# Macaron FFN, mixer, FFN in one launch: three slots of the first FFN routed early, W2 loaded by expert, mixer weights made later, the last pair and the last affine step shared with VectorE

## The chip, the cores and the metric

The kernel is one launch on one core of a Trainium2 chip. The metric is the time of that launch in device microseconds (us), as the median of three runs. All inputs come from HBM and the output goes back there. Everything is float32, and TensorE's products are either plain float32 or split into a high and a low part of the type fp32r.

## The reference

The input is `x` of shape (2, 1024, 128). Three layers follow, each after a layer norm without parameters, each added to `x`:

```
x = x + 0.5 * ffn(layernorm(x))
x = x + mamba(layernorm(x))
x = x + 0.5 * ffn(layernorm(x))

ffn(x):                                 # same weights both times; 8 experts, hidden width 512
    w = softmax(x @ Wg + bg);  keep the two largest, divided by (their sum + 1e-8)  -> cw
    for e in range(8):
        out += cw[:, e] * (gelu(x @ W1[e] + b1[e]) @ W2[e] + b2[e])
    return layernorm(out) * gamma + beta
mamba(x):                               # inner width 256, 16 states, convolution of 4 taps
    x, z = split(x @ in_proj);  x = silu(conv(x) + conv_b)
    dt_low, B, C = split(x @ x_proj);   dt = softplus(dt_low @ dt_proj + dt_bias)
    h_t = exp(dt_t * A) * h_(t-1) + dt_t * B_t * x_t;   y_t = sum over states of h_t * C_t
    return ((y + D * x) * silu(z)) @ out_proj
```

Every expert is computed for every token; the two chosen ones differ from the rest only in that their weight is not zero.

## The kernel before, in words

**Units and slots.** The 2048 tokens are five units: two of 256 tokens, then three of 512 (`UNITS`). The work of the two FFNs is nine slots (`SLOTS`): slots 0 to 4 are the first FFN of units 0 to 4 (slots 0 and 1 have 256 tokens), slot 5 is the second FFN of units 0 and 1 together, slots 6, 7 and 8 that of units 2, 3 and 4. Between the two FFNs of a unit lies its mixer (`FRONT_AT`: from the norm to dt; then 16 "pairs"; `AFTER_AT`: the output projection).

**Steps and ticks.** A slot has 64 steps in 16 ticks of 4. Its quarters hold two experts each: 8 steps of W1 (three products of 128 columns by the slot's tokens, L1072 to L1074, then a Gelu on ScalarE, L882), then 8 steps of W2 (L1108). PSUM has three banks for this (`work`), so TensorE can be at most three uses ahead of the Gelus (`bank_free`, L1046), and the second and third use after a quarter's end wait for VectorE's weighting of its two experts (`gate`, L705). GpSimd adds the weighted outputs (L559, L562).

**The order of everything else** is written in tables: for each piece of work, the slot and step at which each of its parts stands in each engine's program. Every engine runs its program in order, so a part whose input is late holds up all that stands behind it on that engine. `PRE_AT` places the routing of a slot, in the slot before: norm (VectorE, L624 and L628), rstd (GpSimd, L505 to L510), apply (ScalarE, L887), turn (TensorE, L1124), x_hi (ScalarE, L902), split (VectorE, L644), logits (TensorE, 12 products for 512 tokens, L1132 to L1134), top (VectorE, L654 to L659), exp (ScalarE, L907), rest (VectorE, L668 to L698), turn_cw (TensorE, L1141), cw_copy (ScalarE, L913), spread (the DMA queue: the mixing weights go to DRAM and come back spread over the partitions, two experts at a time, L425 and L432). The slots in `GAP` do the same between two slots. All of turn, logits, turn_cw, the output norm and the mixer's front share one PSUM bank, `bank`, in program order. `OUT_AT` places the end of an FFN: turn, norm, rstd, apply, affine (the latter three passes on GpSimd, L571 to L575).

**A pair** is one of the 16 states of one unit, for both halves of the inner width: two decays on ScalarE (L997), two products and two scans on VectorE (L759 to L775), one product with C on VectorE (L780), one on GpSimd (L522) and two additions on GpSimd (L535, L537). `PAIR_TICKS` says in which tick of which slot each of the 80 pairs stands. Before pair 0 of a unit come softplus (ScalarE, L977 to L983, and VectorE, L732 to L738) and `dtu` (VectorE, L745); after its last one, GpSimd gates both halves (L543, L545).

**The start.** SyncE issues unit 0, the small vectors, all eight W1, all eight W2, the mixer's weights and the other units, and waits only then for slot 0's mixing weights. VectorE's program runs: slot 0's norm, the split of W1 in eight pieces with slot 0's routing in between, the mixer's weights (L808 to L817: a wait for all of them, wz, the 1024-wide wx, gamma and beta halved), and then the first gates.

ScalarE needs a table for Gelu, another for Exp, others for Silu and Sigmoid; each change of function between them is an `ACT_TABLE_LOAD`.

## Time and profile before

| what | us |
|---|---|
| median of three runs | 641.19 (639.46, 641.19, 641.90) |
| the profiled execution | 640.33 |
| its span, first to last instruction | 638.5 |
| TensorE busy in the span | 523.0 (82%) |
| ScalarE | 460.9 (72%) |
| VectorE | 442.5 (69%) |
| GpSimd | 411.9 (65%) |
| granted TensorE clock, mean | 0.921 |

The profiled execution took 1.8 us more than its span, and 0.9 us less than the median. Busy time is time in which an engine has an instruction in hand; no engine is busy throughout, so the time is set by chains of waits that go from engine to engine, and the shares above don't say where. A stage is therefore read by its own window, and in it by what each instruction waited for.

### The profile page before, as it was taken

What the parts mean: (1) busy time and instruction counts of PE and PEld (TensorE: products, weight loads), DVE (VectorE), ACT (ScalarE), POOL (GpSimd) and SP (SyncE); (2) the same over time, 40 slices, a digit from 0 to 9 for tenths busy, and PEclk for the clock granted to TensorE, in tenths of its full rate; (3) what the DMA queues carried; (4) which work ended last, traced back from release to release, by engine and by line L of the source; (5) the groups of instructions that cost most, each with busy time, mean ns of one, the idle gap of its engine ahead of it and who ended that gap; (6) DMA issues with size and microseconds to landing.
All of it is one profiled execution on the core that took longest, in us unless ns stands there. A gap on an engine that the chain in (4) does not pass through costs nothing.

```text
span 638.5 us, 7335 instructions
## 1 busy us (share of the span) xinstructions
PE 523.0 (82%) x1903; PEld 335.1 (52%) x1903; DVE 442.5 (69%) x921; ACT 460.9 (72%) x723; POOL 411.9 (65%) x491
## 2 busy tenths in 40 slices
PE   2599868988997898976978896968994899959991
PEld 1598657555554445634635554525662655646650
DVE  3833049497978479898799998999997598531011
ACT  1556698989895898877998897857984688345430
POOL 1064116696698455999867897786999389911424
PEclk9889978999998998997998996977998699959997
DMA  8711022435254243434334333543343045003010
GB/s 240 201 34 43 20 85 77 113 69 109 55 159 65 45 135 100 132 103 114 81 104 126 100 106 99 127 109 99 100 149 99 19 148 148 1 1 101 8 43 16
DMA packets 39863, 58.75 MB, mean 92 GB/s; under 512 B 3383, under 2 KB 22517, under 8 KB 39821
## 3 DMA queue, kind: packets, MB, share of 16 engines
q1 hardware_dynamic: 39260, 58.14, 33.7%
q8 instruction: 15, 0.25, 0.1%
q14 instruction: 28, 0.22, 0.1%
q10 hardware_dynamic: 560, 0.15, 0.1%
HBM read 56.84 MB, written 1.44 MB: 91 GB/s over the span
## 4 chain that ended last, share of the span: by engine, by line
PE 34%; ACT 23%; POOL 17%; DVE 13%; issue 9%; SPq 3%; DMA 1%; POOLq 0%; DVEq 0%; ACTq 0%
PE work L1108 13%; ACT decay L997 5%; ACT hid L882 5%; PE work L1072 4%; PE work L1074 4%; PE work L1073 4%; POOL y_acc L537 3%; POOL seen_p L522 3%; POOL y_acc L535 3%; DVE state L770 2%; DVE drive L775 2%; ACT L997 2%; ACT L882 2%; PE bank L1165 2%; POOL acc L562 2%
## 5 line engine op out<-in xcount | busy, mean ns | idle before, releaser
L1108 PE MATMUL work<-hid,w 128*128 128x512 f32 (+1 forms) x576 | 239.0, 561 | 10.9 <-ACT hid L882 10.9
L882 ACT ACTIVATE hid<-work,cols 128x512 f32<-128x512 f32 (+1 forms) x288 | 176.0, 642 | 54.9 <-PE work L1074 52.8
L1108 PEld LDWEIGHTS work<-hid,w 128*128 128x128 f32 x576 | 110.6, 197 | 104.2 <-issue 79.1
L1072 PE MATMUL work<-x_hi,w_hi 128*128 128x512 f32 (+1 forms) x288 | 129.9, 451 | 28.1 <-ACT hid L882 15.9
L1073 PE MATMUL work<-x_lo,w_hi 128*128 128x512 f32 (+1 forms) x288 | 112.2, 389 | 0.0
L1074 PE MATMUL work<-x_hi,w_lo 128*128 128x512 f32 (+1 forms) x288 | 111.9, 388 | 0.0
L705 DVE SCALAR_TENSOR_TENSOR gated<-work,cols,cwB 128x512 f32<-128x512 f32 (+1 forms) x72 | 48.7, 686 | 88.9 <-PE work L1108 88.5
L562 POOL TENSOR_TENSOR acc<-acc,gated 128x512 f32<-128x512 f32 (+1 forms) x54 | 63.6, 1177 | 64.9 <-DVE gated L705 62.8
L522 POOL TENSOR_TENSOR seen_p<-state,bc 128x512 f32<-128x512 f32 (+1 forms) x80 | 84.9, 1062 | 21.2 <-DVE state L770 18.7
L997 ACT ACTIVATE decay<-dt,a_neg 128x512 f32<-128x512 f32 (+1 forms) x160 | 87.2, 624 | 2.7 <-DVE dt L738 2.4
L1072 PEld LDWEIGHTS work<-x_hi,w_hi 128*128 128x128 f32 x288 | 58.5, 203 | 58.1 <-ACT hid L882 25.8
L535 POOL TENSOR_TENSOR y_acc<-y_acc,seen 128x512 f32<-128x512 f32 (+1 forms) x75 | 80.5, 1074 | 10.9 <-DVE seen L780 10.2
L537 POOL TENSOR_TENSOR y_acc<-y_acc,seen_p 128x512 f32<-128x512 f32 (+1 forms) x75 | 81.5, 1086 | 0.0
L1073 PEld LDWEIGHTS work<-x_lo,w_hi 128*128 128x128 f32 x288 | 59.0, 205 | 12.6 <-issue 5.3
L1074 PEld LDWEIGHTS work<-x_hi,w_lo 128*128 128x128 f32 x288 | 58.6, 203 | 11.0
L770 DVE TENSOR_TENSOR_SCAN state<-decay,carry,drive 128x512 f32<-128x512 f32 (+1 forms) x48 | 52.5, 1093 | 0.0
L775 DVE TENSOR_TENSOR_SCAN drive<-decay,carry,drive 128x512 f32<-128x512 f32 (+1 forms) x48 | 52.1, 1085 | 0.0
L759 DVE TENSOR_TENSOR drive<-dtu,bc 128x512 f32<-128x512 f32 (+1 forms) x80 | 46.6, 583 | 3.1 <-DMA bc<-bc_scratch 2.7
L780 DVE TENSOR_TENSOR seen<-drive,bc 128x512 f32<-128x512 f32 (+1 forms) x80 | 46.3, 579 | 3.6 <-issue 0.2
L882 ACT ACT_TABLE_LOAD x36 | 46.2, 1283 | 0.6
L762 DVE TENSOR_TENSOR drive<-dtu,bc 128x512 f32<-128x512 f32 (+1 forms) x80 | 46.6, 583 | 0.0
L521 POOL COPY carry<-state 128x1 f32<-128x1 f32 x48 | 8.9, 186 | 52.1 <-DVE state L770 48.8
(141 smaller groups left out, 665.7 us busy)
## 6 DMA issues: line engine op xcount, KB each, us to landing
bc<-bc_scratch SPq DMA_DIRECT2D x48, 512.0 KB, 5.0
cwB<-gate_scratch SPq DMA_DIRECT2D x28, 512.0 KB, 4.2
bc<-bc_scratch SPq DMA_DIRECT2D x32, 256.0 KB, 5.0
decay<-in_L_ffn_W SPq DMA_DIRECT2D x8, 256.0 KB, 4.6
w<-in_L_ffn_W SPq DMA_DIRECT2D x8, 256.0 KB, 5.7
cwB<-gate_scratch SPq DMA_DIRECT2D x8, 256.0 KB, 3.5
...
```

The source lines that it names most:

```text
L522: g.tensor_tensor(seen_p[:, 0:w], state[:, q % 2, 0:w], bc[:, q % BCR, 1, 0:w], ALU.mult).then_inc(seen_p_made, 1)
L535: g.tensor_tensor(y_acc[:, 0, 0:w], first[:, 0, 0:w], seen[:, q % 2, 0:w], ALU.add).then_inc(added0, 1)
L537: g.tensor_tensor(y_acc[:, 1, 0:w], first[:, 1, 0:w], seen_p[:, 0:w], ALU.add).then_inc(added1, 1)
L562: g.tensor_tensor(acc[:, 0:w], acc[:, 0:w], gated[:, e % 2, 0:w], ALU.add).then_inc(acc_added, 1)
L770: v.tensor_tensor_scan(state[:, q % 2, 0:w], d1, a1, first[1], ALU.mult, ALU.add).then_inc(scanned1, 1)
L775: v.tensor_tensor_scan(a0, d0, a0, first[0], ALU.mult, ALU.add).then_inc(scanned0, 1)
L882: s.activation(hid[:, e % 2 * M + m, 0:w], work[use % WB][:, 0:w], ACT.Gelu, bias=b1_col[:, e * M + m:e * M + m + 1]).then_inc(gelu_done, 1)
L997: s.activation(decay[:, i % DEC, 0:w], dt[:, u % 2, h, 0:w], ACT.Exp, scale=a_neg[:, h, n:n + 1]).then_inc(decay_made, 1)
L1072: t_.matmul(dst, hi_w, hi_x, start=True, stop=False)
L1073: t_.matmul(dst, hi_w, lo_x, start=False, stop=False)
L1074: return t_.matmul(dst, lo_w, hi_x, start=False, stop=True)
L1108: last = t_.matmul(work[use % WB][:, 0:w], w2[:, e, m, :], hid[:, e % 2 * M + m, 0:w], start=m == 0, stop=m == M - 1)
```

## The change

Six things, in the order of the words of the title and then the tables:

1. Slots 2, 3 and 4 (`KEPT`) are routed in slot 0 rather than in the slot before each. The order of routing becomes 0, 2, 3, 4, 1, 5, ... (`ROUTED`, `nth`). Slot 1's routing stays in slot 0. Since the normalised, turned and split input doesn't fit in the buffers so long, apply, turn, x_hi and split are done a second time shortly before the slot (`AGAIN_AT`). The mixing weights wait in DRAM, which has a buffer for each slot now, and the first spread is at `LOAD_AT`.
2. W2 has a semaphore for each expert, and the loads come in another order: W1 and W2 of the first experts, unit 2, the rest of W1, W2 of experts 2 and 3; everything else (`load_rest`: W2 of 4 to 7, units 3, 4 and 1, the mixer's weights) is issued behind slot 0's mixing weights. The norms of the first FFN's slots stand at their own steps rather than together at step 24 of slot 0.
3. The mixer's weights are made at step 43 of slot 0 (`SETUP_AT`), on VectorE and, for A, on ScalarE.
4. For pair 79, the last, VectorE does the product with C of half 1, its addition and its gate; GpSimd keeps half 0.
5. For the last slot, the three affine passes are cut in two: tiles 0 and 1 on GpSimd, tiles 2 and 3 on VectorE; the output is stored in two pieces.
6. The tables have other numbers: one pair goes from slot 1 to slot 3 and one from slot 5 to slot 7; softplus stands at step 39 rather than 36 (unit 0) and at 39 rather than 38 (unit 2) (`FRONT_AT`, sp); some gates and output steps move.

```diff
-PAIR_TICKS = {1: (10, 13, 14, 15),
+PAIR_TICKS = {1: (10, 13, 14),
...
-              5: (1, 2, 3, 6, 6, 8, 9, 10, 12, 12, 13, 13, 14, 15, 15),
+              5: (2, 3, 6, 6, 8, 9, 10, 12, 12, 12, 13, 14, 15, 15),
...
-              7: (2, 3, 6, 7, 8, 11, 12, 15)}
+              7: (1, 2, 3, 7, 7, 8, 11, 12, 15)}
...
 PRE = ("norm", "rstd", "apply", "turn", "x_hi", "split", "logits", "top", "exp", "rest", "turn_cw", "cw_copy", "spread")
-PRE_AT = {1: (40, 40, 43, 45, 46, 51, 53, 57, 59, 59, 61, 63, 60),
-          2: (21, 24, 23, 36, 36, 42, 47, 50, 47, 54, 59, 59, 62),
-          3: (23, 35, 26, 35, 35, 35, 40, 46, 44, 54, 58, 62, 62),
-          4: (13, 14, 25, 33, 33, 29, 38, 41, 47, 50, 54, 54, 57),
...
+PRE_AT = {1: (0, (38, 37, 41, 43, 43, 45, 47, 49, 46, 53, 55, 55, 57)),
+          2: (0, (4, 4, 8, 10, 10, 12, 14, 16, 19, 20, 22, 22, 28)),
+          3: (0, (18, 18, 22, 24, 24, 26, 28, 30, 33, 34, 36, 36, 38)),
+          4: (0, (25, 25, 29, 31, 31, 33, 35, 37, 40, 40, 42, 42, 44)),
...
+KEPT = (2, 3, 4)
+
+SETUP_AT = 43
+AGAIN = ("apply", "turn", "x_hi", "split")
+AGAIN_AT = {2: (0, (63, 63, 63, 63)),
+            3: (2, (29, 35, 35, 35)),
+            4: (3, (23, 33, 33, 29))}
+
+LOAD_AT = {2: 51, 3: 55, 4: 56}
...
+            load_w1((0, 1))
+            load_w2((0, 1))
+            load_w1((2, 3))
+            load_x(2)
+            load_w1((4, 5, 6, 7))
+            load_w2((2, 3))
+
+            def load_rest():
+                load_w2((4, 5))
+                load_x(3)
+                load_w2((6, 7))
+                load_x(4)
+                load_x(1)
+                sp.dma_start(win_in, in_w).then_inc(ld_mamba, 16)
...
                     if k in GAP:
                         store_gates(k)
                         spread(k, 0)
+                    if k == 0:
+                        load_rest()
...
+                if q == NQ - 1:
+
+                    wait(dve, added1, q)
+                    dve.wait_ge(scanned1, q + 1)
+                    v.tensor_tensor(seen_p[:, 0:w], state[:, q % 2, 0:w], bc[:, q % BCR, 1, 0:w], ALU.mult).then_inc(seen_p_made, 1)
+                    dve.wait_ge(seen_p_made, q + 1)
+                    v.tensor_tensor(y_acc[:, 1, 0:w], y_acc[:, 1, 0:w], seen_p[:, 0:w], ALU.add).then_inc(added1, 1)
+                    dve.wait_ge(added1, q + 1)
+                    dve.wait_ge(z_silu, 2 * u + 2)
+                    v.tensor_tensor(zs[:, u % 2, 1, 0:w], zs[:, u % 2, 1, 0:w], y_acc[:, 1, 0:w], ALU.mult).then_inc(y_gated, 1)
...
+            def last_affine():
+                k, half = K - 1, tiles(K - 1) // 2
+                dve.wait_ge(applied_o, k + 1)
...
+                v.tensor_tensor(o, o, gb, ALU.mult).then_inc(affine_v, 1)
+                dve.wait_ge(affine_v, 1)
+                v.tensor_tensor(o, o, bb, ALU.add).then_inc(affine_v, 1)
+                dve.wait_ge(affine_v, 2)
+                v.tensor_tensor(x, x, o, ALU.add).then_inc(ffn_added_v, 1)
...
+                        if k == 0 and step == SETUP_AT:
+                            mixer_setup()
...
+            def again_turn(k):
+                pe.wait_ge(applied_g, KEPT.index(k) + 1)
+                bank_use(x_lo_made_g, KEPT.index(k) + 1)
+                for j in range(tiles(k)):
+                    last = t_.transpose(bank[:, j * P:(j + 1) * P], xn[:, j, :], ident[:, :])
+                last.then_inc(x_turned_g, 1)
```

What the numbers of `PRE_AT` do is seen best in the programs themselves. First TensorE in slot 0, from the first W2 on; `hid` is the Gelu's output, `work` the PSUM banks of the experts, `bank` the shared one, `x3` three such instructions. Before:

```order
L1074 MATMUL work<-x_hi,w_lo 128x256
L1108 MATMUL work<-hid,w 128x256 x8
L1072 MATMUL work<-x_hi,w_hi 128x256
L1073 MATMUL work<-x_lo,w_hi 128x256
L1074 MATMUL work<-x_hi,w_lo 128x256
```

And now (the product with the gate matrix comes four times, of which the first and part of the second are shown; the last W2 of the quarter follows them):

```order
L1187 MATMUL work<-x_hi,w_lo 128x256
L1224 MATMUL work<-hid,w 128x256 x3
L1240 MATMUL bank<-ident,xn 128x128 x4
L1224 MATMUL work<-hid,w 128x256 x4
L1255 MATMUL bank<-wg_hi,x_hi 128x8
L1256 MATMUL bank<-wg_lo,x_hi 128x8
L1257 MATMUL bank<-wg_hi,x_lo 128x8
L1255 MATMUL bank<-wg_hi,x_hi 128x8
```

The turn of slot 2's normalised input stands inside the first eight W2 products, and its logits ahead of the last of them.

ScalarE in slot 0, from the second expert's Gelus on. Before:

```order
L882 ACTIVATE hid<-work,cols 128x256 x3
L1044 ACT_TABLE_LOAD
L1044 ACTIVATE a_neg<-a_neg 128x32
L1046 ACTIVATE a_neg<-a_neg 128x32
L882 ACT_TABLE_LOAD
L882 ACTIVATE hid<-work,cols 128x256 x15
```

And now:

```order
L979 ACTIVATE xn<-xs,f_nm,f_rs 128x128 x4
L1010 ACTIVATE x_hi<-bank 128x512
L974 ACTIVATE hid<-work,cols 128x256 x4
L1015 ACT_TABLE_LOAD
L1015 ACTIVATE ex<-sh 128x32
L974 ACT_TABLE_LOAD
L974 ACTIVATE hid<-work,cols 128x256 x3
L1021 ACTIVATE cwT<-bank 8x512
L979 ACTIVATE xn<-xs,f_nm,f_rs 128x128 x4
L974 ACTIVATE hid<-work,cols 128x256
L1010 ACTIVATE x_hi<-bank 128x512
L979 ACTIVATE xn<-xs,f_nm,f_rs 128x128 x4
```

Between the Gelus of one quarter there are now an Exp with two table loads, a copy and two norms of four tiles.

VectorE in slot 0, around the making of the mixer's weights. Before, it stands between the last split of W1 and the first gates:

```order
L620 TENSOR_TENSOR w_lo<-decay,w_hi 128x512
L618 CAST wz_hi<-state 128x256
L620 TENSOR_TENSOR wz_lo<-state,wz_hi 128x256
L811 TENSOR_TENSOR y_acc<-state,bc 128x1024
L618 CAST wx_hi<-y_acc 128x1024
L620 TENSOR_TENSOR wx_lo<-y_acc,wx_hi 128x1024
L816 TENSOR_SCALAR gamma_h<-gamma_h 128x128
L817 TENSOR_SCALAR beta_h<-beta_h 128x128
L705 SCALAR_TENSOR_TENSOR gated<-work,cols,cwB 128x256 x2
```

And now it stands between the end of slot 4's routing (`cw`) and slot 1's split, the gates of experts 4 and 5 and slot 1's top:

```order
L765 TENSOR_TENSOR cw<-num,den 128x32
L679 CAST wz_hi<-state 128x256
L681 TENSOR_TENSOR wz_lo<-state,wz_hi 128x256
L889 TENSOR_TENSOR y_acc<-state,bc 128x1024
L679 CAST wx_hi<-y_acc 128x1024
L681 TENSOR_TENSOR wx_lo<-y_acc,wx_hi 128x1024
L894 TENSOR_SCALAR gamma_h<-gamma_h 128x128
L895 TENSOR_SCALAR beta_h<-beta_h 128x128
L705 TENSOR_TENSOR x_lo<-bank,x_hi 128x256
L772 SCALAR_TENSOR_TENSOR gated<-work,cols,cwB 128x256 x2
L721 TENSOR_TENSOR lg<-bank,bg_sb 128x16
```

It has moved from ahead of the first gates to ahead of the fifth.

## Rows read from the trace of the kernel before

**Rows 1.** Slots 0 to 3: span; busy PE, PEld, DVE, ACT, POOL; clock, DMA, GB/s.

```profile
14.90:54.00 39.10, 31.95 (x173) 29.10 (x174) 24.16 (x91) 21.79 (x46) 10.56 (x22) 0.91 0.38 104
54.00:106.20 52.20, 41.14 (x225) 34.41 (x223) 20.72 (x60) 41.26 (x81) 15.16 (x29) 0.90 0.19 52
106.20:173.20 67.00, 61.18 (x233) 37.60 (x231) 52.09 (x135) 60.95 (x104) 47.50 (x80) 1.00 0.38 88
173.20:255.10 81.90, 70.52 (x237) 41.48 (x235) 61.67 (x147) 68.16 (x104) 55.81 (x85) 0.96 0.42 104
```

**Rows 2.** Timeline of TensorE, slot 0: start, us, instruction, [idle before <-releaser].

```profile
21.91 3.61 PE L1108 MATMUL work<-hid,w 128*128 128x256 f32 x16
...
31.39 0.58 PE L1072 MATMUL work<-x_hi,w_hi 128*128 128x256 f32 x1 [5.52 <-DVE gated L705]
```

**Rows 3.** Timeline of VectorE, slot 0.

```profile
23.70 0.69 DVE L620 TENSOR_TENSOR w_lo<-decay,w_hi 128x512 fp32r<-128x512 f32 x1
25.92 0.29 DVE L618 CAST wz_hi<-state 128x256 fp32r<-128x256 f32 x1 [1.53 <-DMA wout_sb<-in_L_attn_out_proj_w]
...
34.66 0.84 DVE L624 BATCH_NORM_STATS2 f_st<-xs 128x6 f32<-128x128 f32 x4
35.54 0.38 DVE L628 BATCH_NORM_AGGREGATE f_mv<-f_st 128x2 f32<-128x6 f32 x4
```

**Rows 4.** Timeline of GpSimd, slot 0: first and last of the four of one rstd.

```profile
34.32 0.24 POOL L505 TENSOR_SCALAR f_rs<-f_mv 128x4 f32<-128x4 f32 x1
...
36.08 0.20 POOL L510 TENSOR_TENSOR f_nm<-f_nm,f_rs 128x4 f32<-128x4 f32 x1
```

**Rows 5.** Timeline of ScalarE: slot 0, and a norm of four tiles in slot 3.

```profile
16.46 1.28 ACT L882 ACT_TABLE_LOAD   x1
17.76 1.21 ACT L882 ACTIVATE hid<-work,cols 128x256 f32<-128x256 f32 x3
...
196.23 1.65 ACT L887 ACTIVATE xm<-xs,m_nm,m_rs 128x128 f32<-128x128 f32 x4 [2.32 <-POOL m_nm L510]
```

**Rows 6.** Timeline of TensorE: logits, first and last of twelve products; four transposes.

```profile
94.21 0.36 PE L1132 MATMUL bank<-wg_hi,x_hi 128*128 128x8 f32 x1
...
95.54 0.25 PE L1134 MATMUL bank<-wg_hi,x_lo 128*128 128x8 f32 x1
...
104.20 0.60 PE L1141 MATMUL bank<-ident,cw 128*8 128x128 f32 x4
```

**Rows 7.** Timeline of TensorE and ScalarE, slot 1.

```profile
88.42 2.07 PE L1108 MATMUL work<-hid,w 128*128 128x256 f32 x4 [5.63 <-ACT hid L882]
...
96.77 0.23 ACT L907 ACTIVATE ex<-sh 128x32 f32<-128x32 f32 x1 [2.26 <-DVE sh L659]
...
98.84 0.39 PE L1072 MATMUL work<-x_hi,w_hi 128*128 128x256 f32 x1 [1.88 <-ACT hid L882]
```

**Rows 8.** Busy time and granted clock of a stretch in slot 0.

```profile
28.50:35.30 6.80, 3.91 (x18) 3.91 (x19) 6.59 (x31) 3.20 (x6) 2.92 (x8) 0.50 0.27 83
```

**Rows 9.** Chain that ended last, end of slot 3.

```profile
240.34 0.43 DVE same L668
...
245.91 0.71 DVE dtu L745
...
251.26 1.28 POOL y_acc L535
```

**Rows 10.** Timeline of VectorE, slot 5: the gate that releases TensorE.

```profile
359.28 0.74 DVE L705 SCALAR_TENSOR_TENSOR gated<-work,cols,cwB 128x512 f32<-128x512 f32 x1
```

**Rows 11.** Timeline of GpSimd and VectorE, end of slot 4.

```profile
333.48 2.18 POOL L535 TENSOR_TENSOR y_acc<-y_acc,seen 128x512 f32<-128x512 f32 x1 [0.27 <-DVE seen L780]
...
334.64 2.10 DVE L735 SCALAR_TENSOR_TENSOR sp_b<-sp_a,sp_b 128x1024 f32<-128x1024 f32 x1
```

**Rows 12.** Timeline of GpSimd and the DMA queue, the end.

```profile
631.86 1.26 POOL L571 TENSOR_TENSOR on<-on,gamma_h 128x512 f32<-128x512 f32 x1 [1.62 <-ACT on L887]
...
635.83 0.39 SPq L464 DMA_DIRECT2D out<-xs  x1
```

More of the change, by code:

```diff
@@ L600, in _ @@
                         adds(k, step)
-                        if k == 0 and step == M * FIRST_NORMS:
-                            for i in range(1, K):
-                                if not second(i):
-                                    pre_rstd(i)
                         for u, _ in front_steps(k, step, ("rstd",)):
@@ L853, in _ @@
                         for i, name in pre_steps(k, step, ("norm", "split", "top", "rest")):
[L854 removed]
+                            if name == "norm":
                                 pre_norm(i)
@@ L1048, in _ @@
                             cw_copy(k)
+                        for i, name in again_steps(k, step, ("apply", "x_hi")):
+                            if name == "apply":
+                                again_apply(i)
+                            else:
+                                again_high(i)
                         for u, name in front_steps(k, step, ("apply", "xm_hi", "x0", "x1", "z0", "z1", "low", "dtr0", "dtr1", "sp")):
```

256 lines of the change are left out of this document (155 added, 101 removed), and 10 rows, old and new, of tables (FRONT_AT, PAIR_TICKS, PRE_AT).

## The prediction

> **What bounds the kernel now.** I read the windows by slot first: no engine fills its slot, TensorE comes nearest (61.2 of 67.0 us in slot 2), and slot 0 is the emptiest, with 32.0 us of TensorE, 24.2 of VectorE and 21.8 of ScalarE in 39.1 us [rows 1]. Then the chain of waits: in slots 1 to 3 it runs through the shared PSUM bank from TensorE to ScalarE and back, with VectorE's routing in it at the end of slot 3, from where the pairs on GpSimd carry it on [rows 9]. Then the timelines, for what ended each long wait. In slot 0 TensorE stands 5.52 us at the start of the second quarter, until the first gate [rows 2]; VectorE was done with W1's splits at 24.39, waited 1.53 us for the last weight of the mixer, and made the mixer's weights until the gates at some 30.9 [rows 3]. The clock was at its lower level, 1.2 GHz (0.50), from 28.5 to 35.3, behind that wait [rows 8].
>
> **The change, part by part.** I add everything to the profiled execution's own time, 640.33 us, which lies 0.9 under the median. What differs from it by under 0.5% (3.2 us) this measurement can hardly tell from no change.
>
> *Slot 0: routing of three more slots.* Prices for one slot of 512 tokens: norm 1.26 us on VectorE [rows 3]; rstd 1.96 on GpSimd [rows 4]; apply 1.65 on ScalarE and each change of table 1.28 [rows 5]; turn and turn_cw 0.6 each and twelve logits products 1.6 at the full clock on TensorE [rows 6]; split about 0.7 (as the 0.69 of W1's low part [rows 3]) and the 18 small steps of top and rest about 4.2 where nothing else slows them. Engine time alone would fit. But the engines take the parts in order, so I walk the hops. Times are those of the trace; up to 21.9 nothing differs.
>
> First quarter. The norm of slot 2 (step 4) stands on VectorE behind all eight splits, so it runs from 24.4 to 25.7 and the rstd to 27.7. ScalarE's apply (step 8) ends at 29.3. The turn (step 10) stands behind three of eight W2 steps of 0.45 (3.61 us for eight [rows 2]), so TensorE waits there from 23.3 to 29.3. Turn, x_hi and split end at 30.6, 31.2, 31.9. Four W2 steps, part at the low clock, the logits (1.6) and one more W2 step follow: the second quarter starts at 35.0. Before, it could go on at 31.4 less the one use of 0.4 done ahead, 31.0. The old stall goes (slot 0's mixing weights no longer queue behind the loads, so the first gate would be free at 27), but **the stall is replaced by a longer one: +4.0**.
>
> Second quarter, from 35.0. ScalarE has four Gelus of 0.40, a table load, Exp, a table load, three Gelus, the copy, a norm of four tiles, a Gelu, x_hi and another norm, one after another: 46.7. Slot 2's turn_cw waits for its weights at 40.8, slot 3's turn for its apply at 43.8; five W2 steps and the logits end at 47.6, the other three W2 steps at 48.9. Then slot 4's turn waits for slot 3's top, which stands behind the gate of that last W2 step: 50.3. The old quarter took 8.0 us (31.0 to 39.0); this one takes 15.3: **+7.3**.
>
> Third quarter, from 50.3. The Gelus stand behind x_hi and two table loads again; slot 3's weights are ready at 54.9, those of slot 4 at 60.6, since its Exp and a table load come after all eight Gelus; turn_cw, slot 1's turn and four W2 steps end at 64.2. The mixer's weights, 4.9 us, start at 60.6 and end at 65.5; only then slot 1's split, the gates of experts 4 and 5 and slot 1's top can run, and ScalarE returns to Gelu at 69.1. The fourth quarter's second use waits for gate 4; I put its start at 67.3: 17.0 us against 6.9, **+10.1**. So the moved setup isn't hidden either: it costs some 2 us of waiting here.
>
> Fourth quarter, from 67.3: eight Gelus from 69.1, W2 to 76.0, the repeated turn to 76.6. 9.3 against 8.1: +1.2. **Slot 0 in all: 54.0 becomes 76.6, +22.6.** Bounds: from below the engines' added work alone (TensorE 3 x 2.8 + 0.6 = 9 us, and half of the 27 us that ScalarE gets more), some +15; from above +28, if each of the new waits costs clock as the old one did [rows 8]. I add 1.7 for one more such half-speed stretch on the path: +24.3.
>
> *DMA.* The loads behind slot 0's weights are some 10 us of issuing on SyncE from about 23.5; the spread for experts 2 and 3 lands near 37 and its gate is at 46; units 3 and 4 land before 33, their norms stand at 36 and 41. W2 by expert removes no wait that the timeline shows. Zero; bounds 0 and +3, if a spread queues behind the weights.
>
> *Slot 1.* Routing of slot 2 leaves it, and softplus goes from step 36 to 39, behind the last Gelus of the quarter. TensorE's wait of 5.63 us for a Gelu behind softplus [rows 7] then turns into a wait at the next quarter, which ends when decays and one table load are done, about 93.8 in the old time; it ended at 98.8 before, since Exp for slot 2's routing (2.26 us of waiting) and the table came first [rows 7]. -5.0, and -1.6 for turn, turn_cw and the slower Gelus: **-6.6**. Bounds -4 and -9. The pair that leaves slot 1 was beside other work.
>
> *Slot 2.* TensorE is busy 61 of 67 us [rows 1], ScalarE as well, and the repeated part of slot 3's routing stays. The removed logits end in a wait for the same Gelus. Left: the copy and Exp, **-0.9**; bounds 0 and -4.
>
> *Slot 3.* The repeated apply no longer stands between the two halves of x: -1.6. Slot 4's rest, on VectorE from 240.3 until dtu can follow at 245.4 [rows 9], leaves the chain; against it, softplus at step 39 makes dt 1.3 later. The first sum on GpSimd (251.3 [rows 9]) also needs D * x from ScalarE, which comes behind the Gelus; it gets 3.3 earlier. **-4.9**; bounds -2 and -9. The pair that comes in from slot 1 fits in an idle stretch of 2.9 us of VectorE before softplus.
>
> *Slots 4 to 7.* Slot 5's early pair leaves VectorE, so the gate at 359.3 [rows 10] comes with its W2 (-1.8), and the decays at the slot's start are two fewer (-1.3): **-3**; bounds 0 and -4.5. In slot 7 the added pair meets engines busy for under three quarters of the time, while TensorE sets the pace: 0; bound +4. Pair 79 shared: GpSimd's gate of its last half ended 1 us before W2 did, so nothing before, and it pays for the added pair.
>
> *The end.* Three passes of 1.26 us [rows 12] become three of about 0.73 on GpSimd with VectorE beside them: -1.6 if both run freely. But where an addition on GpSimd met VectorE's softplus it took 2.18 us rather than 1.26, and VectorE's 2.10 [rows 11, 12]: the two wait for each other. Serially -0.4; I take -1.0. This is what the Trainium skill says in "SBUF — State Buffer", SBUF: two separate sides: VectorE, in an instruction with two SBUF inputs, and GpSimd share a pair of ports that one holds for a whole instruction; by that rule alone the end would give 0.5 rather than 1.6.
>
> Sum: 640.3 + 24.3 - 6.6 - 0.9 - 4.9 - 3.0 - 1.0 = 648.2. **Forecast 648 us.**
>
> A rule weighed: a table load takes 1.28 us and the next Gelu starts 0.02 us behind it [rows 5], so I count 1.28. The Trainium skill, "ScalarE: Activation LUTs", What ACT_TABLE_LOAD costs, adds a drain of about 1.38 us to each change. By it the six loads around the three added Exps would cost some 8 us more in slot 0; the rows here don't bear it out.
>
> **Rivals.**
> *The dense slots give back more than slot 0 takes (faster).* The routing that leaves slots 1 to 3 is small VectorE work that runs at up to 0.7 us a step beside GpSimd, as in rows 9, and it sits in the chain. If each of the three slots gave its low bound (-9, -4, -9), slots 5 to 7 gave -4.5, and slot 0 cost only +17: 640.3 + 17 - 26.5 - 1 = 630. Half way there, 635. It decides once slot 0 costs under 12 us or the rest gives over 27. For it: slot 0 is the only slot with room on all engines. Against it: there, each hop waits for one before it. Chance 0.23.
> *They cancel.* Slot 0 at +17 with the rest as forecast gives 641. Chance 0.15.
> *The clock falls with slot 0's waits.* Eight waits of 1 to 6 us there instead of one, and each half-speed stretch of 7 us costs up to 3 (as rows 8): two more give 654. Part of the slower side.
> *The added pair ends slot 7.* If GpSimd falls behind there, +4: 652. Likewise.
>
> **How the numbers follow.** My likeliest case and the two above it hold 0.62, cancelling 0.15, faster 0.23. The range leaves one in ten on each side: 634 (most of the faster case) to 657 (slot 0 at +28 with the clock, and the pair).
>
> **What would show it.** Right: slot 1's first W1 product starts near 77 rather than 54; TensorE waits about 6 us inside the first W2 for ScalarE's xn; the wait for the first gate is gone; slot 1 takes about 45.5 us, slot 3 about 77; VectorE has no small steps in slots 1 to 3; slot 8 is unchanged and the end about 1 us shorter. Wrong: slot 0 ends before 66, or slots 1 to 5 together take 35 us less; then the routing was worth more on the chain than I gave it.

## The result and the profile after

The changed kernel takes 662.12 us (median of four runs, 660.13 to 667.08) against 641.55 us for the kernel before: a ratio of 1.031, with a 95% interval of 1.027 to 1.036. The forecast was 648 us, in a range of 634 to 657: the sign is right, the size is not, and the time lies outside the range. The profiled run took 660.13 us, its span 658.3 against 638.5.

I cut both spans at TensorE's first W1 product of each slot, as the prediction did. These are the lengths in us (one profiled execution each):

| | start | 0 | 1 | 2 | 3 | 4 | 5 | 6 | 7 | 8 | end |
|---|---|---|---|---|---|---|---|---|---|---|---|
| before | 14.9 | 39.1 | 52.2 | 67.0 | 81.9 | 84.3 | 84.9 | 77.4 | 68.1 | 54.4 | 14.5 |
| after | 14.4 | 64.5 | 49.9 | 66.7 | 79.7 | 83.3 | 83.8 | 77.3 | 71.7 | 53.7 | 13.3 |
| difference | -0.5 | +25.4 | -2.3 | -0.3 | -2.2 | -1.0 | -1.1 | -0.1 | +3.6 | -0.7 | -1.2 |

The windows of the changed kernel for slots 0 to 3 and for slot 7 (columns as in [rows 1]):

```profile
14.38:78.90 64.52, 48.20 (x237) 40.84 (x238) 36.72 (x149) 35.56 (x73) 11.03 (x22) 0.84 0.24 68
78.90:128.82 49.92, 38.94 (x205) 32.59 (x204) 16.27 (x42) 35.40 (x71) 16.70 (x30) 0.86 0.23 65
128.82:195.50 66.68, 60.51 (x216) 36.76 (x215) 43.65 (x106) 60.07 (x102) 44.22 (x72) 0.97 0.34 86
195.50:275.23 79.73, 68.23 (x220) 39.76 (x219) 62.81 (x141) 67.97 (x104) 59.61 (x90) 0.96 0.37 100
...
519.62:591.33 71.71, 61.49 (x201) 38.48 (x202) 55.47 (x92) 43.91 (x63) 49.55 (x44) 0.88 0.26 78
```

Against [rows 1], slot 0 has 16 us more of TensorE, 12.6 of VectorE and 13.8 of ScalarE, and takes 25 longer, with the mean clock at 0.84 rather than 0.91. What left the later slots is as clear in the busy times (VectorE -4.4 in slot 1, -8.4 in slot 2), and hardly shows in their length.

How far a single profile can be trusted slot by slot, two runs below tell. e13, the changed kernel with nothing altered, has 68.4 us in slot 0 where this profile has 64.5, and in slots 5, 6 and 7 it has 83.0, 76.5 and 70.7, each some 1 us less. e8, with the order of before in its slots, has 79.5 in slot 6, 2.1 more. So a difference of 1 or 2 us in one slot, or of some us in slot 0, is not a finding by itself.

TensorE's timeline in slot 0 of the changed kernel, from its first W2 on:

```profile
21.52 2.54 PE L1224 MATMUL work<-hid,w 128*128 128x256 f32 x6
28.82 1.11 PE L1240 MATMUL bank<-ident,xn 128*128 128x128 f32 x4 [4.75 <-ACT xn L979]
...
41.21 1.02 PE L1264 MATMUL bank<-ident,cw 128*8 128x128 f32 x4 [2.99 <-DVE cw L765]
```

The wait of 5.52 us for a gate [rows 2] is gone, and in its place is one of 4.75 us inside the first W2, for the xn of slot 2's routing. The prediction's walk had that wait end at 29.3, and it ended at 28.8. Its second, third and fourth quarters started at 35.0, 50.3 and 67.3 in the forecast, at 35.1, 52.1 and 68.6 in the trace.

The end, where VectorE and GpSimd now share the last affine step (their two timelines):

```profile
652.82 0.42 DVE L904 TENSOR_TENSOR on<-on,gamma_h 128x256 f32<-128x256 f32 x1 [3.60 <-ACT on L979]
653.28 0.83 DVE L906 TENSOR_TENSOR on<-on,beta_h 128x256 f32<-128x256 f32 x1
654.14 0.83 DVE L908 TENSOR_TENSOR xs<-xs,on 128x256 f32<-128x256 f32 x1
```

```profile
652.86 0.96 POOL L637 TENSOR_TENSOR on<-on,gamma_h 128x256 f32<-128x256 f32 x1 [1.62 <-ACT on L979]
653.90 0.79 POOL L639 TENSOR_TENSOR on<-on,beta_h 128x256 f32<-128x256 f32 x1
654.77 0.78 POOL L641 TENSOR_TENSOR xs<-xs,on 128x256 f32<-128x256 f32 x1
```

The last pass ends 2.7 us after the first begins, against three passes of 1.26 us [rows 12].

### The profile page after: what moved, and what is told of

The parts are those of the page before. It is cut to its first block, busy times and chain, and to the rows that moved or that the text cites. A ratio compares the mean times of both kernels' runs of the same rounds, so it can differ in the third digit from the quotient of the medians.

```text
span 658.3 us, 7391 instructions
## 1 busy us (share of the span) xinstructions
PE 538.5 (82%) x1915; PEld 346.3 (53%) x1915; DVE 446.8 (68%) x930; ACT 468.3 (71%) x738; POOL 408.0 (62%) x488
## 4 chain that ended last, share of the span: by engine, by line
PE 42%; ACT 22%; POOL 14%; DVE 11%; issue 9%; SPq 0%; DMA 0%; POOLq 0%; DVEq 0%; ACTq 0%
PE work L1224 17%; PE work L1185 5%; PE work L1187 5%; PE work L1186 5%; ACT decay L1105 4%; ACT hid L974 4%; POOL seen_p L583 3%; POOL y_acc L600 2%; POOL y_acc L596 2%; PE bank L1288 2%; ACT L974 2%; ACT L1105 1%; PE bank L1289 1%; PE bank L1290 1%; DVE drive L842 1%
## 5 line engine op out<-in xcount | busy, mean ns | idle before, releaser
L1224 PE MATMUL work<-hid,w 128*128 128x512 f32 (+1 forms) x576 | 241.7, 566 | 6.3 <-ACT hid L974 6.3
L1224 PEld LDWEIGHTS work<-hid,w 128*128 128x128 f32 x576 | 113.0, 201 | 100.8 <-issue 80.6
L1185 PE MATMUL work<-x_hi,w_hi 128*128 128x512 f32 (+1 forms) x288 | 133.0, 462 | 29.6 <-DVE gated L772 16.1
L1186 PE MATMUL work<-x_lo,w_hi 128*128 128x512 f32 (+1 forms) x288 | 115.7, 402 | 0.0
L1187 PE MATMUL work<-x_hi,w_lo 128*128 128x512 f32 (+1 forms) x288 | 115.4, 401 | 0.0
L1185 PEld LDWEIGHTS work<-x_hi,w_hi 128*128 128x128 f32 x288 | 61.1, 212 | 60.6 <-ACT hid L974 23.6
L600 POOL TENSOR_TENSOR y_acc<-y_acc,seen_p 128x512 f32<-128x512 f32 (+1 forms) x74 | 80.1, 1083 | 0.0
L1186 PEld LDWEIGHTS work<-x_lo,w_hi 128*128 128x128 f32 x288 | 61.5, 214 | 13.1 <-issue 5.3
L1187 PEld LDWEIGHTS work<-x_hi,w_lo 128*128 128x128 f32 x288 | 61.2, 212 | 11.5
L842 DVE TENSOR_TENSOR_SCAN drive<-decay,carry,drive 128x512 f32<-128x512 f32 (+1 forms) x48 | 52.1, 1086 | 0.0
L979 ACT ACTIVATE xn<-xs,f_nm,f_rs 128x128 f32<-128x128 f32 x44 | 18.1, 480 | 23.1 <-POOL f_nm L570 23.1
```

Of the source, the lines that this page charges most:

```text
L600: g.tensor_tensor(y_acc[:, 1, 0:w], first[:, 1, 0:w], seen_p[:, 0:w], ALU.add).then_inc(added1, 1)
L842: v.tensor_tensor_scan(a0, d0, a0, first[0], ALU.mult, ALU.add).then_inc(scanned0, 1)
L1185: t_.matmul(dst, hi_w, hi_x, start=True, stop=False)
L1186: t_.matmul(dst, hi_w, lo_x, start=False, stop=False)
L1187: return t_.matmul(dst, lo_w, hi_x, start=False, stop=True)
L1224: last = t_.matmul(work[use % WB][:, 0:w], w2[:, e, m, :], hid[:, e % 2 * M + m, 0:w], start=m == 0, stop=m == M - 1)
```

## The experiments

**First question: early routing, or everything else in the change?** My theory R said that early routing is the loss; the rival T that the rest of the change has a large part. (The letters of the theories are those of the expectations, which are given word for word before each result.)

**e1**, no slot routed early:

```diff
-          2: (0, (4, 4, 8, 10, 10, 12, 14, 16, 19, 20, 22, 22, 28)),
+          2: (1, (-40, -40, 23, 36, 36, 42, 47, 50, 47, 54, 59, 59, 62)),
...
-KEPT = (2, 3, 4)
+KEPT = ()
```

> The changed kernel with the routing of slots 2, 3 and 4 back in slots 1, 2 and 3, where it was before (their norms in slot 0 at step 24, nothing repeated); all else of the change stays. Theory R (early routing is what costs): slot 0 takes 40 to 43 us, slot 1 about 50, slot 3 about 82, slot 7 keeps its +3.7 and the end its -1.2, so the sum is 642 to 646. Rival T (the other table moves, the load order and the setup at step 43 carry the loss): slot 0 stays above 48 us or slots 1 to 6 are longer than in the kernel before, and the sum is 650 or more.

Measured: 651.20 us, ratio 1.013 (1.010 to 1.017); slot 0 at 41.3 us, slots 1 to 4 at 53.6, 68.7, 83.9 and 88.1, slot 7 at 71.7, the end 13.3. Neither theory had it whole: slot 0 came back as R said, but the total did not, since slots 1 to 4 were 9 us longer than before. The rest of the change costs 1.3% when nothing is routed early.

**e5**, as e1 with the old tables (`PAIR_TICKS`, `GATE_AT`, `OUT_AT`, `FRONT_AT`, `AFTER_AT` of before):

> As e1 (no slot routed early), and the tables of steps for pairs, gates, the second half's norms, the mixer's front and its output are those of the kernel before. What is left of the change: load order, W2 by expert, mixer weights at step 43, shared last pair and last affine. Theory S (what e1 lost, some 9.5 us, sits in these tables): slots 1 to 4 go back to 52, 67, 82 and 84, slot 7 to 68, and the sum is 641 to 643 (slot 0 at 41, the end at -1.2). Rival L (load order, setup and the new waits lost it): the sum stays at 648 or more, and slots 1 to 4 stay long.

Measured: 646.62 us, ratio 1.004 (1.001 to 1.008); slots 0 to 4 at 41.7, 53.6, 67.0, 82.6, 83.9, slot 7 at 68.9. S holds for slots 2 to 4. Slot 1 stayed 1.4 us above the kernel before, slot 0 kept 2.6 us of loss, which is the new loads and the setup, and the sum is 3.6 above what S gave. So without early routing the new tables cost some 5 us (the medians of e1 and e5), and the loads with the setup some 5 more (e5 against e8, below, 646.62 and 641.08).

**e6**, the changed kernel with those old tables:

> The changed kernel with its three slots routed early, but the tables of steps for pairs, gates, norms, front and output of the kernel before. If table moves and early routing add up: the changed kernel less what the tables cost in e1 (9 or 10), so 652 to 655. If the tables are there to carry the early routing (the pairs and gates fit the emptier slots 1 to 4), the moves cost only where nothing is routed early, and the sum is 658 to 664: slot 4 then at 87 or more, slot 7 at 68.

Measured: 663.10 us, ratio 1.032 (1.027 to 1.036); slots 0 to 7 at 63.9, 48.6, 67.0, 82.7, 82.5, 87.2, 78.6, 68.1. The sum is the second case's, though slot 4 isn't (82.5, where it had 87). The parts do not add up: with the slots routed early, the old tables take as long as the new ones, which hurt only without it. From e5 to e6 early routing alone adds 22.2 us to slot 0, and slots 1 to 5 together go from 371.9 to 367.8, **4.0 us back**. From e1 to the changed kernel the same step gives 14.5 back, because there the slots had first been made longer.

Slot 3 shows where the missing gain went. All of TensorE's waits of 0.2 us or more there in e5, and then in e6:

```profile
193.59 0.50 PE L1183 MATMUL work<-x_hi,w_hi 128*128 128x512 f32 x1 [1.41 <-ACT hid L972]
201.37 1.11 PE L1304 MATMUL bank<-ident,xm 128*128 128x128 f32 x4 [4.02 <-ACT xm L977]
216.98 0.50 PE L1286 MATMUL bank<-xm_s,wz_hi 128*128 128x512 f32 x1 [1.06 <-ACT u L1033]
223.68 0.63 PE L1238 MATMUL bank<-ident,xn 128*128 128x128 f32 x4 [0.69 <-ACT xm L1075]
230.91 0.27 PE L1253 MATMUL bank<-wg_hi,x_hi 128*128 128x8 f32 x1 [0.46 <-ACT dt L1050]
239.46 1.13 PE L1222 MATMUL work<-hid,w 128*128 128x512 f32 x2 [0.24 <-ACT hid L972]
246.25 0.50 PE L1183 MATMUL work<-x_hi,w_hi 128*128 128x512 f32 x1 [3.27 <-ACT hid L972]
```

```profile
211.27 0.50 PE L1185 MATMUL work<-x_hi,w_hi 128*128 128x512 f32 x1 [1.40 <-ACT hid L974]
219.72 1.12 PE L1306 MATMUL bank<-ident,xm 128*128 128x128 f32 x4 [4.67 <-ACT xm L979]
240.69 0.63 PE L1247 MATMUL bank<-ident,xn 128*128 128x128 f32 x4 [0.69 <-ACT xm L1077]
256.47 1.12 PE L1224 MATMUL work<-hid,w 128*128 128x512 f32 x2 [2.30 <-ACT hid L974]
263.15 0.80 PE L1185 MATMUL work<-x_hi,w_hi 128*128 128x512 f32 x1 [3.45 <-ACT hid L974]
```

The logits products have left the bank, TensorE comes to W2 sooner, and waits 2.30 us instead of 0.24 for the same Gelu. TensorE has 1.3 us less to do there (71.24 against 69.90 busy) and the slot's length stays at 82.6 and 82.7.

**Second question: which of the three slots costs.** **e2** routes only slot 2 early, **e3** slots 2 and 3, **e12** only slot 2, in the second quarter:

```diff
-          2: (0, (4, 4, 8, 10, 10, 12, 14, 16, 19, 20, 22, 22, 28)),
+          2: (0, (18, 18, 22, 24, 24, 26, 28, 30, 33, 34, 36, 36, 38)),
```

> As the changed kernel, but of the three slots only slot 2 is routed in slot 0; slots 3 and 4 are routed where they were before. Theory R, by my walk (first quarter +4.0, setup at 43 some +2): slot 0 takes 46 to 50 us, slot 1 about 48, the sum is 646 to 650. If each slot cost the same third of what slot 0 lost, slot 0 would take 48 and slot 1 50. If the cost comes only once two slots overlap, slot 0 takes under 44.

> As the changed kernel, but slot 4 is routed in slot 3 as before; slots 2 and 3 early. By the walk slot 3's part costs 7 us of the second quarter and some of the third: slot 0 takes 54 to 58 us, slot 3 goes back to about 82, the sum is 652 to 658. If the third slot costs nothing more, slot 0 takes 64 as in the changed kernel and the sum is 662 or more.

> As e2 (of the three only slot 2 early), but at steps 18 to 38 of slot 0 instead of 4 to 28. In e2 the turn waited inside the first W2 for an apply that had only just got its norm behind the eight W1 splits, and the first quarter took 21.8 us against 10.5. Theory P (the place is what costs): first quarter 10.5 again, second 12 to 15, slot 0 at 45 to 49, the sum 650 to 654. Rival W (one routing costs TensorE its chain of hops wherever it stands): the second quarter takes 18 or more, slot 0 is at 53, the sum 657 to 659.

| | median | ratio | slot 0 | its quarters |
|---|---|---|---|---|
| e1 (none) | 651.20 | 1.013 | 41.3 | 10.5, 8.3, 12.7, 9.8 |
| e2 (slot 2) | 658.54 | 1.024 | 53.8 | 21.8, 10.8, 9.9, 11.3 |
| e12 (slot 2, later) | 654.89 | 1.017 | 49.3 | 11.0, 13.4, 14.0, 10.9 |
| e3 (slots 2, 3) | 662.16 | 1.030 | 59.6 | 20.3, 15.3, 12.9, 11.0 |
| changed (all three) | 662.12 | 1.031 | 64.5 | 20.7, 17.0, 16.5, 10.3 |

e2 and e3 both miss my numbers (slot 0 at 46 to 50 and 54 to 58, the sums at 646 to 650 and 652 to 658). The first slot alone costs 12.5 us, half of slot 0's loss, with TensorE waiting 6.25 us for xn inside the first W2; the second costs 5.8 more and the third 4.9, and that third is repaid later in full (e3 and the changed kernel take the same time). In e12 the first quarter is free again and the second takes 13.4, as P had it; slot 0 takes 49.3, just over its bound, and the sum is 0.9 over. So the place is a part of the price: 4.5 of 12.5 us in slot 0, and 3.65 us between the medians. The rest is the hops together with the clock, which these runs don't separate: TensorE ran at 1.2 GHz in slot 0 for 6.8 us in e1, 13.7 in e12 and 20.5 in e2.

**Third question: the mixer's setup.** **e7** is the changed kernel with VectorE's part at step 56:

```diff
-                        if k == 0 and step == SETUP_AT:
+                        if k == 0 and step == 56:
                             mixer_setup()
```

> The changed kernel with VectorE's mixer setup at step 56 instead of 43, so behind the gates of experts 4 and 5 and slot 1's routing; ScalarE's part stays. Theory of my walk (the setup of 4.9 us stands in front of gates 4 and 5 and holds the third quarter by 2 us or more): third quarter 16.5 to 12 to 14.5 us, fourth at most +1, the sum 658 to 660. Rival: VectorE is no bound there, or the same wait comes at the fourth quarter's gates: slot 0 stays at 64.5 and the sum at 662.

Measured: 653.31 us, ratio 1.020 (1.012 to 1.028), lower than I expected; three of the four runs took 653.1 to 653.5, the fourth 662.2, and the interval just touches that of the changed kernel. Slot 0 fell to 61.1 us (third quarter 16.5 to 14.5, fourth 10.3 to 9.1); the wait of 1.81 us for slot 1's x_lo, which stood behind the setup, is gone. The profiled run gained 7.0 us on the first profile of the changed kernel: 3.4 in slot 0, 0.9 in slot 1, and 2.9 in slots 5 to 8. Those 2.9 are not the setup's: in e13, below, the changed kernel with nothing altered, slots 5 to 8 add up to 283.5 us, as they do in e7. Against e13 the gain is 8.5 us, of which 7.3 lie in slot 0, where TensorE ran at 1.2 GHz for 17.1 us in e7 and 30.7 in e13. So the setup's own price in slot 0 is 3.4 us in one comparison and 7.3 in the other, by the clock's pattern. In slot 1 it is the second quarter that is shorter, and its instructions are the same (the changed kernel, then e7):

```profile
86.08:104.12 18.04, 15.19 (x81) 11.62 (x79) 2.23 (x8) 9.21 (x21) 3.55 (x7) 0.91 0.06 18
```

```profile
82.79:99.29 16.50, 13.56 (x80) 10.72 (x79) 2.22 (x8) 9.20 (x21) 3.55 (x7) 1.00 0.06 19
```

VectorE, ScalarE and GpSimd have the same work to 0.01 us; a clock of 0.91 instead of 1.00 is worth 1.5 us there.

**Fourth question: the clock in slot 0.** **e9** puts matmuls that nobody reads in front of two of TensorE's waits, **e13** is the changed kernel once more:

```diff
             def turn_x(k):
+                if k == 2:
+                    filler(16)
...
             def turn_cw(k):
+                if k == 2:
+                    filler(11)
```

> The changed kernel, with matmuls that nobody reads in front of two of TensorE's waits in slot 0: 16 (about 3.9 us) ahead of slot 2's turn at step 10, where it waits 4.75 us, and 11 (2.7 us) ahead of slot 2's turn_cw, where it waits 2.99. Theory C (the lower clock behind these waits costs on the path): the granted clock stays at its upper level over 27 to 48 us, the first W2, logits and x_hi there go by sooner, slot 0 takes 58 to 62 instead of 64.5 and the sum is 656 to 660. Rival: the path goes through ScalarE and VectorE, the faster TensorE only waits longer; slot 0 stays at 64 or more and the sum at 661 to 664.

> The changed kernel once more, nothing altered. If the clock's pattern is fixed by the kernel, slot 0 takes 64.5 us again and the sum is 660 to 662. If the pattern slips against the program from run to run, as e4 suggests, slot 0 takes anything from 61 to 71 with slots 1 to 8 within 2 us of the first profile, and the runs spread over 655 to 668.

Measured: e9 660.54 us (1.025, 1.019 to 1.030), e13 660.84 (1.027, 1.023 to 1.031): no difference. Slot 0's quarters are 19.6, 20.1, 17.9 and 10.9 in both, to the tenth; the fillers took 2.18 and 1.41 us of the two waits (0.14 each; I had reckoned with 0.24), and the stretches of lower clock are as good as the same: 42.6 to 63.1 us in e9, 41.9 to 62.3 in e13, whose slot 0 starts 0.7 earlier. Theory C is not borne out by this means; but as the fillers did not raise the clock, they don't show what a higher clock there would give. But e13 has the changed kernel's instructions and 68.4 us in slot 0, and e4 (below), whose slot 0 is the same too, has 71.4. Slot 0 in e13, then in e4:

```profile
14.30:82.70 68.40, 51.06 (x236) 44.23 (x237) 36.71 (x149) 36.14 (x73) 11.03 (x22) 0.78 0.23 65
```

```profile
14.86:86.27 71.41, 55.31 (x237) 47.82 (x238) 36.80 (x149) 36.07 (x73) 11.03 (x22) 0.71 0.22 60
```

The other engines' work is the same within 0.6 us, the clock goes 0.84, 0.78, 0.71 and the slot 64.5, 68.4, 71.4. TensorE ran at 1.2 GHz for 20.5, 30.7 and 41.0 us of it, against 6.8 in the kernel before. The pattern slips against the program from run to run, so this slot has no single length. Slots 1 to 8 of e13 are within 1.1 us of the first profile each, and its four runs spread over 659.85 to 663.19, as the second case had it.

**Fifth question: slot 7.** **e4** undoes it:

```diff
-              5: (2, 3, 6, 6, 8, 9, 10, 12, 12, 12, 13, 14, 15, 15),
+              5: (1, 2, 3, 6, 6, 8, 9, 10, 12, 12, 12, 13, 14, 15, 15),
-              7: (1, 2, 3, 7, 7, 8, 11, 12, 15)}
+              7: (2, 3, 6, 7, 8, 11, 12, 15)}
...
-          7: (9, 0, 6, 13, 38),
+          7: (9, 2, 6, 13, 32),
...
-           7: (18, 19),
+           7: (20, 21),
```

> The changed kernel with slot 7 as before: its tick-1 pair back in slot 5, its gates, and the steps of the output norm and affine as they were. If the pairs and the norm ahead of the first gates on VectorE made slot 7's second quarter 3.8 us longer, slot 7 falls from 71.7 to about 68, slots 5 and 6 stay within 0.5, and the sum is 658.5. Rival: slot 5's decays and gate take it back (slot 5 +2 to +3) and the sum is 660 to 662. If the lengthening was a matter of the clock alone, slot 7 stays at 71 or more.

Measured: 664.88 us, ratio 1.036 (1.029 to 1.042). Slot 7 fell from 71.7 to 68.2 as expected, and slot 5 rose from 83.8 to 88.9: the rival, by more than the 2 to 3 us that it gave. The sum is above both forecasts; the slot 0 of this profile is the one of 71.4 us. VectorE's timeline of the changed kernel in slot 7 shows the mechanism:

```profile
536.06 0.69 DVE L847 TENSOR_TENSOR seen<-drive,bc 128x512 f32<-128x512 f32 x1
536.67 0.88 DVE L685 BATCH_NORM_STATS2 o_st<-bank 128x6 f32<-128x128 f32 x4
537.59 0.38 DVE L689 BATCH_NORM_AGGREGATE o_mv<-o_st 128x2 f32<-128x6 f32 x4
537.89 1.38 DVE L772 SCALAR_TENSOR_TENSOR gated<-work,cols,cwB 128x512 f32<-128x512 f32 x2
```

The gates of both first experts run back to back, behind a pair and slot 6's output norm; TensorE's second quarter goes on behind the first of them, after a wait of 2.03 us. That quarter takes 13.4 us before and in e4, 17.1 in the changed kernel and 16.5 in e13. e4 moves the pair, the gates and the norm together, so which of them holds it is not shown.

**Sixth question: the shared end, and what of the rest is worth keeping.** **e8** is the order of work of before with only the end shared. **e10** is e5 with the setup at step 56; **e11** also moves the norms of slots 2 to 4 to slot 1.

> The kernel before in its order of work, with the last pair and the last affine step shared between GpSimd and VectorE; loads, setup, routing and tables as before (semaphores count slots as in the changed kernel). Both theories: slots 0 to 8 as before within 1 us, the end from last W2 to the last store 13.3 instead of 14.5, the sum 640 to 641. If it comes to more than 643, the new waits or the shared pair cost something that I gave no price.

> As e5 (no slot early, tables of before), but VectorE's mixer setup at step 56 instead of 43. In e5 the setup stood in front of gates 4 and 5 (third quarter 10.9 us against 6.9 before). If that is what e5 lost: third quarter about 7, fourth at most 10, slot 0 at 38 to 39, the sum 642 to 644. If the setup costs as much at the fourth quarter's gates, slot 0 stays at 41 and the sum at 646.

> As e10, and the norms of slots 2, 3 and 4 moved from slot 0 (step 24, where VectorE stands for unit 1's rows, loaded last, with the gates of experts 2 and 3 behind it) to slot 1's first quarter, slot 1's norm to step 38. If those norms hold the second quarter by 1 to 2 us: slot 0 at 35 to 37, slot 1 at most +1, the sum 637 to 640, under the kernel before. Rival: the gain of the second quarter is lost in the third, where slot 0's gates, slot 1's norm and the old clock meet; the sum is 641 to 643.

Measured: e8 641.08 us, ratio 0.998 (0.995 to 1.000); its end takes 13.3 us, but slots 6 and 7 are 2.1 and 1.2 longer than before in its profile, outside the 1 us that I gave. e10 643.90 (1.001, 0.998 to 1.004): the median lies in the range that I gave, but not for its reason, since the third quarter grew to 14.4 instead of falling to 7 and slot 0 took 43.4. e11 649.71 (1.009, 1.006 to 1.013), the opposite of what I expected: slot 0 stayed at 41.3 and slot 1 rose to 57.7. VectorE's timeline of e10 in the second quarter:

```profile
27.66 0.47 DVE L770 SCALAR_TENSOR_TENSOR gated<-work,cols,cwB 128x256 f32<-128x256 f32 x1
33.00 0.49 DVE L683 BATCH_NORM_STATS2 f_st<-xs 128x6 f32<-128x128 f32 x2 [4.86 <-DMA xs<-in_L_attn_hidden_states]
...
38.42 0.88 DVE L770 SCALAR_TENSOR_TENSOR gated<-work,cols,cwB 128x256 f32<-128x256 f32 x2 [1.14 <-issue]
```

Unit 1's rows are loaded last, the norms wait for them, and the gates of experts 2 and 3 stand behind. In e11, with no norm there, those gates still came only at 36.9, behind their spread, which SyncE issues after the rest of the loads. In e17, below, where that spread is issued first, the first of those gates comes at 31.1. In the changed kernel both are hidden by the longer slot 0.

**e14** keeps the old loads and puts the setup at step 47, **e16** at step 31; **e15** has the new loads with unit 1's rows among the first of the rest and the second spread ahead of them, **e17** the same with the setup at step 33 (ScalarE's part at 59); **e18** cuts VectorE's setup in two:

```diff
+                    if k == 0:
+                        spread(0, 1)
+                        load_rest()
...
+                        if k == 0 and step == 33:
+                            mixer_setup()
+                        if k == 0 and step == 63:
+                            conv_setup()
```

> As e8 (before, with the shared end), but VectorE's mixer setup at step 47 of slot 0 instead of ahead of all gates; loads in the old order. The gates of experts 0 and 1 come when their spread lands, near 28.5, instead of behind the setup at 30.9: second quarter 13.8 to 11, third 6.9, fourth 8 to 10; slot 0 at 36 to 38 instead of 39.1, the sum 637.5 to 640. If the setup costs as much in the fourth quarter as it gave in the second, the sum is 641 to 642.

> As e14, and the loads in the changed kernel's manner (W2 of experts 0 to 3 early, the rest after slot 0's first spread) with the spread for experts 2 and 3 issued before the rest of the loads, unit 1's rows among the first of them, and the norms of slots 1 to 4 at step 32 behind the gate. If e10 lost its gain to that spread (its gate came at 36.9) and to the norms behind unit 1's rows: second quarter 8, third 7 to 8, fourth 8 to 10, slot 0 at 34 to 36, the sum 635 to 638. If the third quarter is held by slot 1's routing instead, slot 0 stays at 39 or more and the sum at 641 to 644.

> As e14, but the setup at step 31, right behind the gates of experts 2 and 3 and some 7 us ahead of the next gates (step 46) and of slot 1's x_lo (step 51), where e14's TensorE waited 3.91 us. If the place is what costs: second quarter 11.9 as in e14, third 6.9, fourth back to 8.1, slot 0 at 37 to 38 against 39.7 in e8, the sum 638 to 640.5. If VectorE is short of time in slot 0 as a whole, the third or fourth quarter grows by 2 or more and the sum is 642 or more.

> As e15, but ScalarE's part of the setup at step 59 instead of 16 (there it held the second quarter's Gelus for 12.12 us, waiting for the mixer's loads) and VectorE's at step 33, behind the norms. Second quarter 8 to 9, third 7 to 10 (the setup may still wait for its loads until some 38 us, with the gates of step 46 behind it), fourth 8, slot 0 at 34 to 38, the sum 636 to 640. If the loads come too late for that place, the third quarter takes 11 or more and the sum is 641 or more.

> As e17, but only the z weights and the two scalings stay at step 33 of slot 0 (1.5 us of VectorE); the convolution's weights (wx, its high and low part, 3.9 us) move to step 63, behind slot 0's last gates. If the setup in front of the gates of step 46 is what e17 lost: the gate comes at 39.5 instead of 43.0, the fourth quarter takes 10.5 to 11.5 instead of 14.4, slot 0 35 to 36.5, slot 1 as before within 1, the sum 637.5 to 639. Rival: slot 1's routing holds the fourth quarter (top and rest waited for Exp until 51.3), the fourth quarter stays at 13 or more and the sum at 640 to 642.

| | median | ratio (95%) | slot 0's quarters | TensorE's long waits there |
|---|---|---|---|---|
| e8 | 641.08 | 0.998 (0.995 to 1.000) | 10.6, 14.1, 6.9, 8.1 | 5.70 us for a gate behind the setup |
| e14 | 646.30 | 1.004 (1.002 to 1.007) | 11.0, 11.9, 6.9, 14.5 | 3.93 us for the spread of the first gate, 3.91 for x_lo behind the setup |
| e15 | 655.65 | 1.017 (1.014 to 1.021) | 10.4, 22.3, 6.9, 14.4 | 12.12 us for a Gelu, 4.45 for x_lo behind the setup |
| e16 | 640.15 | 0.997 (0.995 to 1.000) | 10.1, 13.2, 6.9, 8.2 | 4.58 us for the spread of the first gate |
| e17 | 641.09 | 0.998 (0.996 to 1.000) | 10.2, 7.7, 6.9, 14.4 | 3.49 us for a gate behind the setup |
| e18 | 638.24 | 0.992 (0.989 to 0.995) | 10.3, 8.0, 6.9, 8.5 | none over 2 us |

e15 was my slip: ScalarE's Exp of the setup stands at step 16 and waited for loads that now come late, with eight Gelus behind it. The others tell one story: the setup costs what stands behind it. Ahead of slot 1's x_lo or of a gate the fourth quarter is some 6 us longer (e14, e17; 3.9 and 3.5 of it the wait itself, and behind it TensorE at its lower clock for 6.8 us); in a free stretch it costs nothing (e16, 8.2 in the fourth quarter against 8.1). The sum of e14 is above both of its cases, and e17 lost in the fourth quarter what I had looked for in the third. The medians of e16 and e17 are below the kernel before by less than the 0.5% that I take for a difference. Cut in two (e18), the early loads and spread keep their 6 us in the second quarter and the fourth takes 8.5, where I had 10.5 at best. VectorE in e18, the first piece and then the second:

```profile
38.09 0.43 DVE L679 TENSOR_TENSOR wz_lo<-state,wz_hi 128x256 fp32r<-128x256 f32 x1
...
38.82 0.48 DVE L770 SCALAR_TENSOR_TENSOR gated<-work,cols,cwB 128x256 f32<-128x256 f32 x1
...
48.62 0.48 DVE L770 SCALAR_TENSOR_TENSOR gated<-work,cols,cwB 128x256 f32<-128x256 f32 x1 [0.91 <-PE work L1226]
49.02 1.97 DVE L893 TENSOR_TENSOR y_acc<-state,bc 128x1024 f32<-128x1024 f32 x1
```

Slot 0 takes 33.7 us, 5.4 less than before, but slot 1's first quarter 3.1 more (10.3 against 7.2), in which TensorE waits 1.87 us for slot 0's last sum and runs at 1.2 GHz from 52.1 to 55.5. e18 is the one version that beats both kernels by more than 0.5%: 0.8% under the one before, 3.6% under the changed one (638.24 against 662.12). What the cut alone gives is less sure: e17 and e18 differ by 0.6% in their ratios, with intervals that don't meet, but the two profiled runs took 638.67 and 639.01 us, as slots 1 to 8 gave slot 0's 5.4 us back, 2.0 of them in slot 6.

## Why the prediction was right in sign and wrong in size

The profiled run took 660.1 us and my sum was 648.2. Of these 11.9 us, slots 1 to 5 are 8.6, slot 7 is 3.6 and slot 0 is 1.1; the start, slots 6 and 8 and the end take 1.4 off.

- **Slots 1 to 5 give back 15.4.** This is the step that failed: they gave 6.8 (slot 1 -2.3 for -6.6, slot 2 -0.3 for -0.9, slot 3 -2.2 for -4.9, slots 4 and 5 -2.1 for -3), and 7.0 in e13. I took work off the chain and counted the time up to the next engine that I could see. In slot 3 the next wait for ScalarE's Gelu took its place (0.24 to 2.30 us, above). In slot 1 the middle quarters did shrink, by 8.5 us in all, but the last grew by 6.3, from 10.5 to 16.8. Its gates stand on VectorE behind softplus, dtu and the first pair, and TensorE waits for them (VectorE, then TensorE, of the changed kernel):

```profile
112.89 0.69 DVE L799 SCALAR_TENSOR_TENSOR sp_b<-sp_b,sp_r 128x512 f32<-128x512 f32 x1 [7.89 <-ACT sp_b L1089]
...
118.83 0.87 DVE L772 SCALAR_TENSOR_TENSOR gated<-work,cols,cwB 128x256 f32<-128x256 f32 x2
```

```profile
119.36 0.58 PE L1185 MATMUL work<-x_hi,w_hi 128*128 128x256 f32 x1 [6.65 <-DVE gated L772]
```

  That wait ended 40.5 us into the slot, near the 39.8 of the forecast. What I had wrong is what lay behind it. Before, three W1 steps of the quarter were done when TensorE went on at 98.84 [rows 7]; now it was one, and the clock was at its lower level from 115.9 to 126.1. The rest of the slot took 9.5 us, against 7.3 before and 5.8 in the forecast.
- **Slot 0, +22.6 and 1.7 for the clock.** Measured +25.4. The walk from hop to hop met each quarter's start within 1.8 us in this profile, and the slot's end within 2.3; in e13, the same kernel, the end came 6.2 late, so the closeness is in part luck. What it had too small is the clock: I allowed one more half-speed stretch, and there were 13.7 us more at the lower level than before in this profile, 24 and 34 in e13 and e4. With those, slot 0 is 29.3 and 32.3 us longer than before, over my upper bound of +28. The 27 us of ScalarE in my lower bound were too many: it got 13.8 more, and TensorE 16.2 rather than 9, a part of that at the lower clock.
- **The setup "costs some 2 us".** e7 says 3.4 in slot 0 against one profile and 7.3 against the other. I had its gates right and the rest too small. I had also put the loads at zero, and that held only because the long slot 0 covers them; e10 and e11 show the uncovered price: norms that wait for unit 1's rows, and gates at 36.9 us that come at 31.1 when their spread is issued first.
- **Slot 7, zero with a bound of +4.** It took 3.6 more (2.6 in e13). I named the rival but put it on GpSimd; it was VectorE's queue, with the output norm moved ahead of the gate in the same stroke. Slot 5 gave 1.1 for my 3. With the pair put back (e4) it is 5.1 longer, and in e6, with all the old tables, 3.4; slot 7 takes most of that back.
- **The end, -1.0.** Measured -1.2, and e8 alone shows 0.2% with an interval that reaches to no change. The rule that I weighed there, in the Trainium skill's "SBUF — State Buffer", SBUF: two separate sides, is borne out in part: VectorE's passes go from 0.42 to 0.83 us beside GpSimd's. By that rule alone the six passes would exclude one another; with 0.42 for VectorE's shortest pass and 0.73 for a sum of this width on GpSimd in e10 they would then fill 3 x 0.42 + 3 x 0.73 = 3.5 us, an estimate, and from the first start to the last end they took 2.7. The measurement decides: the instructions of the two engines did run partly side by side. The prediction's own -0.4 and 0.5 for the serial case don't agree; three passes of 1.26 less this 3.5 are 0.3.
- The last pair's sharing moved nothing, as forecast.

Open: what sets the clock's pattern in slot 0 (the fillers did not change it), and how much of e7's gain is the setup's and how much the pattern's. Also open is whether e2's first quarter would shrink with slot 2's norm ahead of W1's splits; that was not tried.
